# A four-layer graph network: the next graph's first layer inside the graph before it

## The diff under test

The projection of the next graph's nodes is made between the two attention layers, moved to SBUF (`lin0`), and put back into the accumulator by an identity matmul inside the second convolution. The maxima are transposed there too, and projected at the end of the iteration. The one-hots take the kinds' buffer, so ScalarE copies the next graph's kinds later. The gather buffer has 92 rows in place of 68, with other places for the tiles. The selection of tiles 3 and 4 goes from the start of the iteration into the loop over tiles of the first attention. The mask is made after the norm.

```diff
-FIRST = (0, 25, 50, 0, 25, 50, 14, 37)
-FREED = (-1, 0, -2, 1, 2, 3, 1, 2)
-GROWS = 68
+FIRST = (0, 25, 50, 68, 0, 12, 25, 34)
+FREED = (-2, 0, None, None, 1, None, 2, None)
+GROWS = 92
...
-        onehot = sb("onehot", [P, T, N], F16)
+        onehot = kinds[:, :, :].bitcast(F16)
+        lin0 = sb("lin0", [P, N], F32)
...
 # SyncE, iteration: order of the loads
                 if left >= 4:
-                    for t in range(3):
+                    for t in range(5):
                         load_adj(g + 4, t)
                 if left >= 1:
                     for t in range(3, 6):
                         load_kinds(g + 1, t)
-                if left >= 4:
-                    load_adj(g + 4, 3)
-                    load_adj(g + 4, 4)
-                if left >= 1:
+                    load_agg(g + 1)
                     for t in range(6, T):
                         load_kinds(g + 1, t)
-                    load_agg(g + 1)
...
 # ScalarE, projections
+                if more:
+                    act.wait_ge(half0_ps, g + 2)
+                    nc.scalar.copy(lin0[:, :], psA[:, :]).then_inc(half0_sb, 1)
 # ScalarE, iteration
-                if left >= 1:
-                    act.wait_ge(mask_ready, 3 * g + 3)
-                    for t in range(3):
-                        copy_kinds(g + 1, t)
                 elu(g, 1)
                 split(g, 1)
                 if left >= 1:
-                    for t in range(3, 6):
+                    act.wait_ge(mask_ready, 3 * g + 3)
+                    if left >= 3:
+                        act.sem_inc(act_turn, 1)
+                        act.wait_ge(lists_ps, g + 4)
+                        act.sem_inc(act_turn, 1)
+                    for t in range(6):
                         copy_kinds(g + 1, t)
                 elu(g, 2)
                 if left >= 1:
+                    move_aggT(g + 1)
                     for t in range(6, T):
                         copy_kinds(g + 1, t)
...
 # VectorE, attention1
-                along = [(5 + i % 2, i // 2) for i in range(2 * PASSES)]
+                along = [(first + i % 2, i // 2) for first in (3, 5) for i in range(2 * PASSES)]
...
-                        for tile, n in along[3 * t:3 * t + 3]:
+                        for tile, n in along[6 * t:6 * t + 6]:
 # VectorE, iteration
-                dve.wait_ge(kinds_sb, 8 * g + 8)
-                V.tensor_scalar(flat(mask[:, :, :]), flat(kinds[:, :, :]), 0.0, -BIG, ALU.is_le, ALU.mult).then_inc(mask_ready, 1)
-                if left >= 3:
-                    select(g + 3, o, (3, 4))
                 dve.wait_ge(x_in, 16 * g + 16)
-                if left >= 2:
-                    hand_over(g, q)
...
                 norm(q, left)
+                dve.wait_ge(kinds_sb, 8 * g + 8)
+                V.tensor_scalar(flat(mask[:, :, :]), flat(kinds[:, :, :]), 0.0, -BIG, ALU.is_le, ALU.mult).then_inc(mask_ready, 1)
+                if left >= 2:
+                    hand_over(g, q)
...
 # TensorE
+            def nodes_part(g, q):
+                pe.wait_ge(h0_ready, g + 1)
+                transposes(psB, flat(h0[q][:, :, :]), ident[:, :]).then_inc(h0T_ps, 1)
+                for h in range(2):
+                    nc.tensor.matmul(psA[:, COLS[h]], ones[0:1, :], b0_row[0:1, :], start=True, stop=False, skip_group_check=True)
+                pe.wait_ge(h0T_sb, g + 1)
+                for t in range(T):
+                    rows = slice(t * P, (t + 1) * P)
+                    last = nc.tensor.matmul(psA[:, rows], aggT[:, rows], w0[:, 0, :], start=False, stop=False, skip_group_check=True)
+                last.then_inc(half0_ps, 1)
+            def nodes_again(g):
+                pe.wait_ge(half0_sb, g)
+                for h in range(2):
+                    nc.tensor.matmul(psA[:, COLS[h]], ident[:, :], lin0[:, COLS[h]], start=True, stop=False, skip_group_check=True)
+            def turn_maxima(g):
+                pe.wait_ge(agg_in, 16 * g + 16)
+                for h in range(2):
+                    transpose_half(psC, flat(hn[:, :, :]), h).then_inc(aggT_ps, 1)
+            def maxima_part(g):
...
 # TensorE, conv, after the last matmul into psD
+                if following:
+                    nodes_again(g + 1)
+                    turn_maxima(g + 1)
                 for h in range(2):
                     pe.wait_ge(hc_ready, 4 * g + 2 * n + h + 1)
                     transpose_half(psB, hcT, h).then_inc(hc_ps, 1)
 # TensorE, iteration
-                project(g, 1)
+                if left >= 1:
+                    nodes_part(g + 1, 1 - q)
+                project(g, 1, more=left >= 1)
...
-                conv(g, 1)
+                conv(g, 1, following=left >= 1)
+                if left >= 1:
+                    maxima_part(g + 1)
```

More of the change, by code:

```diff
@@ L194, in gnn_stack @@
         lin0_ps = sem("lin0_ps")
+        h0T_sb = sem("h0T_sb")
+        half0_ps = sem("half0_ps")
+        half0_sb = sem("half0_sb")
+        lists_taken = sem("lists_taken")
         mask_ready = sem("mask_ready")
@@ L310, in _ @@
                 load_adj(0, t)
-                load_kinds(0, t - 1)
-            load_kinds(0, T - 1)
             load_adj(1, 0)
@@ L322, in _ @@
             load_x(1, 1)
+            for t in range(3, 6):
+                load_kinds(0, t)
             load_agg(0, first=True)
+            for t in range(6, T):
+                load_kinds(0, t)
             def iteration(g, q, left=4):
@@ L328, in iteration @@
                         load_kinds(g + 1, t)
-                if left >= 3:
-                    load_adj(g + 3, 5)
-                    load_adj(g + 3, 6)
                 if left >= 2:
@@ L336, in iteration @@
                 if left >= 3:
-                    load_adj(g + 3, 7)
+                    for t in range(5, T):
+                        load_adj(g + 3, t)
                 if left >= 2:
@@ L411, in gather_tile @@
                 slots = SLOTS[t]
-                if t < 6 and not (first and t < 3):
+                if FREED[t] is not None and not (first and FREED[t] <= 0):
                     pool.wait_ge(reduced, 8 * g + FREED[t])
@@ L468, in _, with projections @@
         def _(act):
-            def projections(g, layer):
+            def projections(g, layer, more=False):
                 for h in range(2):
@@ L566, in split, with move_h0T, move_aggT @@
                         nc.scalar.copy(parts[:, k, COLS[h]], (rest, tmp)[k - 1][:, COLS[h]]).then_inc(part_sb, 1)
-            def iteration(g, q, left=4):
+            def move_h0T(g):
                 act.wait_ge(h0T_ps, g + 1)
-                nc.scalar.copy(hT[:, :], psB[:, :]).then_inc(hT_sb, 1)
+                nc.scalar.copy(aggT[:, :], psB[:, :]).then_inc(h0T_sb, 1)
+            def move_aggT(g):
                 for h in range(2):
@@ L573, in iteration @@
                     nc.scalar.copy(aggT[:, COLS[h]], psC[:, COLS[h]]).then_inc(aggT_sb, 1)
+            def iteration(g, q, left=4):
                 if left >= 1:
@@ L587, in iteration @@
                 if left >= 1:
+                    move_h0T(g + 1)
                     normalise_x(g, q, 2)
-                projections(g, 1)
+                projections(g, 1, more=left >= 1)
                 if left >= 2:
@@ L631, in _ @@
             nc.scalar.mul(conv_negb[:, :], conv_b[:, :], -1.0)
-            for t in range(T):
-                copy_kinds(0, t)
             act.wait_ge(norm0_ready, 2)
             normalise0(1, 1)
+            move_h0T(0)
+            act.wait_ge(lists_ps, 3)
+            act.sem_inc(act_turn, 1)
+            for t in range(6):
+                copy_kinds(0, t)
+            move_aggT(0)
+            for t in range(6, T):
+                copy_kinds(0, t)
             with act.Fori(0, (B - 4) // 2) as pair:
@@ L817, in hand_over @@
                 dve.sem_inc(dve_turn, 1)
+                dve.wait_ge(lists_taken, g + 1)
                 V.tensor_copy(order[q][:, :, :], listed[:, :, :]).then_inc(lists_ready, 1)
@@ L1024, in iteration @@
                 if left >= 3:
-                    step(list_nodes(g + 3, listed))
+                    list_nodes(g + 3, listed).then_inc(lists_taken, 1)
                 if left >= 4:
@@ L1084, in _ @@
             select(3, 1, (0, 1))
-            step(list_nodes(2, listed))
+            list_nodes(2, listed).then_inc(lists_taken, 1)
             select(3, 1, (2,))
@@ L1117, in transpose_half, with project @@
                 return last
-            def project(g, layer):
+            def project(g, layer, more=False):
                 weight = (w1, w2T)[layer]
@@ L1125, in project @@
                 for h in range(2):
-                    pe.wait_ge(hT_sb, 9 * g + 4 * layer + h + 2)
+                    pe.wait_ge(hT_sb, 8 * g + 4 * layer + h + 1)
                     last = nc.tensor.matmul(psC[:, COLS[h]], score_w[:, 2 * layer, :], hT[:, COLS[h]], start=True, stop=True)
@@ L1133, in project @@
                     straight(g, 0)
+                if more:
```

(30 more changed lines are left out.)

## The computation

```python
h = relu(layernorm(x)); x = x + L0(adj, h)   # max over the first 25 neighbours, then relu([h, agg] @ W + b)
h = relu(layernorm(x)); x = x + L1(h, adj)   # attention, softmax over axis 1, then elu
h = relu(layernorm(x)); x = x + L2(h, adj)   # attention, softmax over the last axis
h = relu(layernorm(x)); x = x + L3(h, adj)   # two convolutions over the edges with adj == 1, elu after each

# L0
vals, idx = top_k(where(adj != 0, -arange(N), -inf), 25)
agg = max over s of h[idx[:, s]]             # -inf where the edge is not valid
agg = where(degree <= 25, maximum(agg, 0), agg)
out = relu(concatenate([h, agg]) @ W + b)
```

## The kernel as it stood

| | |
|---|---|
| median of 3 runs | 1722.05 us (1720.49 to 1725.93) |
| profiled execution | 1720.8 us, span 1719.1 us |
| TensorE matmul busy | 1051.7 us (61%) |
| VectorE busy | 1255.9 us (73%) |
| ScalarE busy | 674.3 us (39%) |
| GpSimd busy | 1081.6 us (63%) |
| indirect gathers (line 396) | 976, 1012.9 us busy, 380.7 us idle before them |
| VectorE reductions (line 827) | 64, 222.4 us busy, 67.7 us idle before them |

### Profiler output for the unedited kernel

How to read it: one execution, slowest core, us unless ns; L and a number is a source line. 1 busy time by engine, 2 the same in 40 slices (tenths; PEclk the granted TensorE clock), 3 DMA queues, 4 the chain that set the end, 5 groups by cost and what they waited for, 6 DMA issues and landing times.

```text
span 1719.1 us, 20458 instructions
## 1 busy us (share of the span) xinstructions
PE 1051.7 (61%) x6118; PEld 691.8 (40%) x6118; DVE 1255.9 (73%) x3516; ACT 674.3 (39%) x1112; POOL 1081.6 (63%) x1056
## 2 busy tenths in 40 slices
PE   0000004836875776757883788568758876877777
PEld 0000003426442644445442745364427443744373
DVE  6895689689878996799769986895467446733472
ACT  2000000534534542544453544345345435542543
POOL 0077777777677757776777767776777777740000
PEclk9999999868977887968896897788788878887889
DMA  6242335223452235231723154224422432230000
GB/s 207 76 138 73 95 99 178 65 52 82 154 161 52 83 113 186 64 88 57 236 65 84 48 168 143 52 58 119 123 51 63 120 111 50 51 104 13 1 1 13
DMA packets 95531, 158.82 MB, mean 92 GB/s; under 512 B 20326, under 2 KB 62316, under 8 KB 95340
## 3 DMA queue, kind: packets, MB, share of 16 engines
q0 software_dynamic: 33280, 68.22, 16.1%
q1 hardware_dynamic: 62060, 88.62, 15.4%
HBM read 144.18 MB, written 12.58 MB: 91 GB/s over the span
## 4 chain that ended last, share of the span: by engine, by line
PE 32%; DVE 30%; POOL 15%; issue 12%; ACT 8%; DMA 2%; SPq 1%; POOLq 0%; DVEq 0%; ACTq 0%
POOL gath L396 15%; PE psA L1149 7%; DVE best L827 4%; PE psB L1246 3%; DVE score L858 3%; DVE stats L680 3%; PE psA L1214 3%; ACT hn L534 2%; DVE found L780 2%; PE psB L1116 2%; PE psA L1180 2%; PE psD L1180 2%; DVE top L778 2%; PE psC L1127 2%; PE psA L1224 1%
## 5 line engine op out<-in xcount | busy, mean ns | idle before, releaser
L396 POOL DMA_INDIRECT gath<-h_rows,order x976 | 1012.9, 1038 | 380.7 <-issue 300.4
L827 DVE TENSOR_REDUCE best<-gath 128x128 f32<-128x3200 f32 (+3 forms) x64 | 222.4, 3490 | 67.7 <-DMA gath<-h_rows,order 67.2
L1116 PE MATMUL psB<-ident,hn 128*128 128x128 f32 x192 | 53.3, 435 | 253.3 <-ACT hn L534 230.6
L495 ACT ACTIVATE prob<-score,negmax 128x1024 f32<-128x1024 f32 x128 | 147.0, 1148 | 129.2 <-DVE negmax L858 70.9
L1149 PE MATMUL psA<-mask,score 128*128 128x512 bf16 x768 | 168.8, 380 | 0.0
L534 ACT ACTIVATE hn<-xs,shift,root 128x128 f32<-128x128 f32 x168 | 66.9, 480 | 218.6 <-DVE shift L693 218.6
L1116 PEld LDWEIGHTS psB<-ident,hn 128*128 128x128 f32 x192 | 34.3, 217 | 267.7 <-ACT hn L534 243.5
L1214 PE MATMUL psA<-gn,probT 128*128 128x128 f32 x1024 | 134.6, 290 | 0.0
L1246 PE MATMUL psB<-prob,gz 128*128 128x512 f32 x256 | 123.5, 610 | 13.1 <-ACT gz L505 13.1
L1214 PEld LDWEIGHTS psA<-gn,probT 128*128 128x128 f32 x1024 | 129.2, 206 | 0.7
L1190 PE MATMUL psC<-exactly,before_bf 128*128 128x208 bf16 x8 | 2.3, 286 | 204.5 <-DVE exactly L795 204.5
(11 more groups left out here) (164 smaller groups left out, 2361.7 us busy)
## 6 DMA issues: line engine op xcount, KB each, us to landing
raw<-in_adj_dram SPq DMA_DIRECT2D x64, 512.0 KB, 5.0
kraw<-in_adj_dram SPq DMA_DIRECT2D x64, 512.0 KB, 4.3
gath<-h_rows,order POOLq DMA_INDIRECT x976, 2.6
h<-in_x_dram SPq DMA_DIRECT2D x8, 512.0 KB, 9.8
h_rows<-h SPq DMA_DIRECT2D x8, 512.0 KB
xs<-in_x_dram SPq DMA_DIRECT2D x8, 512.0 KB, 4.2
hn<-agg_rows SPq DMA_DIRECT2D x8, 512.0 KB, 6.6
out_dram<-xs SPq DMA_DIRECT2D x8, 512.0 KB, 3.2
```

What stands on the lines that cost most here:

```text
L396: return nc.gpsimd.indirect_dma_start(out=dst, out_offset=None, in_=h0_rows[q][:, :], in_offset=bass.IndirectOffsetOnAxis(ap=order[q][:, t ...
L495: nc.scalar.activation(prob[:, t % 2, :], score[:, t % 2, :], ACT.Exp, bias=negmax[:, t:t + 1], scale=-1.0, accum_out=total[:, t:t + 1]).t ...
L827: V.tensor_reduce(out=best[:, t, :], in_=rows.rearrange("p (s c) -> p c s", c=C), axis=AX_X, op=ALU.max).then_inc(reduced, 1)
L1116: last = nc.tensor.transpose(dst[:, t * P:(t + 1) * P], src[:, t * P:(t + 1) * P], ident[:, :])
```

## Forecast, written ahead of the run

The prediction took the circle of GpSimd's gathers and VectorE's reductions to bound the steady graphs; 16.5 us from three steady graphs, 3 from the next two and 12.5 from the last make 32: 1722 - 32 = 1690 us, range 1672 to 1708.

## Timing with the edit

Change in run time: -1.6%.

The kernel takes 1692.3 us (median of 4 runs, 1689.05 to 1693.86) against 1721.27 us for the kernel before in the same comparison: the ratio is 0.9835, 95% interval 0.9816 to 0.9855. That is 29.0 us less, where 32 were forecast. The profiled execution took 1691.0 us, its span is 1689.2 us.

What follows compares the result with a forecast made beforehand.

Steps and rivals of the forecast that it cites:

- The last graph: Final graph of the kernel, with no gathers behind it: forecast to gain about 12.5 us.
- the locked circle and its cap: GpSimd's gathers and VectorE's reductions wait on each other; VectorE's earlier arrival meets tile 2's gathers, keeping 5.5 of 10 us.
- what can be kept per steady graph: At tile 2's reduction: some 5.5 us kept in each of three graphs, 16.5 us together.
- the 185.4 us: Period claimed for the steady stretch, 717.79 less 532.36.
- how much sooner VectorE comes: VectorE's arrival at tile 1's reduction: forecast about 10 us sooner, from an 18.5 us stretch between graphs less added work.
- The maxima and the kinds: At the end of each graph: added turning of the maxima and later copies of the kinds, forecast to cost some 5 us.
- The passes moved into the first attention's loop: 24 selection passes moved into that loop, whose pace TensorE sets: forecast to cost another 3 or 4 us.
- the gather buffer's 92 rows: Forecast to help little, since GpSimd waits for the scatter of the last tile, in the same order as before.
- Graphs 5 and 6: The two graphs after the steady ones, with less selection and nearly bound by gathers: forecast to gain 3 us together.

## Review

### Why the prediction was right, and which of its steps were not

**The main cause.** The kernel became 29.0 us faster, and this has two parts. The last graph gives some 11.8 of them: with its first layer alone put back into its own iteration, the kernel took 1704.1 us in place of 1692.3. The graphs before give only about 17, because from the scatter of a graph's last tile on, the 68 indirect gathers that GpSimd makes for tiles 0 to 2 of the next graph, and not VectorE, now set the time. Two edits, alone and together, show it: removing 5.6 us of idle TensorE from the end of the graphs left the time at 1691.6 us; with ten gathers of tile 0 left out it was 1661.7 us, and there the same removal took off 21.0 us more (1640.7).

**Right: the locked circle and its cap.** The prediction said that GpSimd's gathers and VectorE's reductions wait for one another in a circle, and that VectorE would come to the reductions sooner and then stand at tile 2's gathers, which restart only after the last scatter. After the change VectorE waits there in each of graphs 1 to 7, 1.7 to 11.0 us, where the kernel before waited in graph 1 only (3.5 us), and the gathers' share of the chain that ended last rose from 15% to 38%.

**Mis-sized: what can be kept per steady graph.** The prediction kept 5.5 us in each of three graphs (2 to 4), 16.5 us together; the traces show 1.7, 1.8 and 3.4, together 6.9. Its term took the gathers to be as fast as before. But the last gather of tile 2 was issued 2.4 us later after the last scatter (means of three graphs 91.5 and 89.0 us). VectorE's second mask of 2.27 us had come so much sooner that it fell among these gathers, and a gather that meets it takes about 3 us, not 0.94. With the mask put behind the reduction of tile 1 the kernel took 1686.9 us, 5.4 us less, and the gain came in the two steady graphs where the mask then missed tile 2's gathers (2.9 and 1.4 us). Two readings were also off, and cost little. The prediction took the gather at 717.79 for tile 2's, but that is the first of tile 3; tile 2's last is at 716.54, and with a landing of 3.8 us, as measured after the change, the room up to the reduction at 725.65 is 5.3 us, not 5.5. And the 185.4 us were taken between the last gather of tile 2 in one graph (532.36) and the first of tile 3 in the next, so they are no period; the last scatters stand 182.9 to 185.4 us apart there, and the sum does not use the figure.

**Wrong: how much sooner VectorE comes.** The prediction had 10 us: 13.5 saved at the start of the graph (18.5 less some 5 for turning the maxima and the later kinds), less 3 or 4 for the 24 selection passes moved into the loop of the first attention. In graph 3 VectorE began tile 1's reduction 89.5 us after the last scatter (711.14 less 621.60) where it had been 93.6: 4.0 us. The maxima and the kinds cost next to nothing: TensorE went from the convolution to `lin0`, to the maxima and on with no idle time above 0.2 us. What cost was a wait that the prediction had not counted: ahead of the second convolution TensorE waits until VectorE has read the sorted lists out of PSUM, 5.63 us idle. And the four matmuls after it took 3.69 us, not 1.88, at a lower granted clock, as these stretches of after show; the last row is the kernel before, around the same four matmuls (columns: length, then busy us and instructions of TensorE, its weight loads, VectorE, ScalarE and GpSimd, then the granted clock):

```profile
631.00:637.40 6.40, 0.86 (x4) 0.46 (x3) 6.31 (x16) 2.62 (x5) 4.88 (x6) 0.50 0.59 209
637.40:642.00 4.60, 4.51 (x9) 1.82 (x10) 4.60 (x20) 3.24 (x4) 3.40 (x4) 0.61 0.43 125
642.00:652.00 10.00, 10.00 (x47) 4.49 (x44) 1.53 (x4) 3.14 (x3) 7.56 (x8) 1.00 0.96 334
...
635.80:638.00 2.20, 2.20 (x8) 0.92 (x7) 2.20 (x6) 0.58 (x1) 1.59 (x3) 1.00 0.22 71
```

The clock was at half (0.50, 1.2 GHz) while TensorE idled and still at half when it began again, and back at 1.00 (2.4 GHz) from 642.00 on; in the kernel before, the same four matmuls had 1.00. The Trainium skill (TensorE: Matmul & The Clock Gate, Part 1: The HAM clock gate) says that the array is throttled by default and that activity releases it; the rise from 0.50 to 1.00 agrees. The idle wait is not what lowered the clock: it was at 0.50 from 631.00, and the wait begins at 631.87. With the wait put later the clock fell too (0.50 from 633.00 to 636.00), and the same four matmuls took 3.12 us. What lowered it stays open. The passes moved into the first attention's loop cost less than forecast: from the first score to the mask it took 29.6 us, against 28.5 before. Wrong as it was, this step moved the time little, as the gathers' cap stood 2.1 us behind it: with the wait put later the kernel took 1691.6 us in place of 1692.3, and VectorE's wait for tile 2 grew from 2.08 to 7.46 us.

**Right: the gather buffer's 92 rows.** They were forecast to help little. GpSimd's gathers had waited for freed rows 0.9 us in the whole kernel; now it is 0.3 us. No run has this edit alone.

**The sum.** The last graph was forecast at 12.5 us and measured 11.8 when its first layer alone was put back (11.0 in that run's last stretch; 14.4 between the traces before and after). Graphs 5 and 6 were forecast at 3 together and gave 4.7, graph 7's gathers 0.6. That the forecast of 1690 us came within 2.3 us is also luck: in the traces 9.6 us too many for the steady graphs stand against 1.9 too few in the last stretch (which takes 174.0 to 180.2 us in runs that leave it as it is), 2.4 in graphs 1 and 5 to 7, and 3.2 us ahead of graph 0's last scatter, which were not forecast. Most of these 3.2 us are one gather of graph 0's tile 7: it took 3.61 us in the kernel before (at 245.78) and 0.95 us after the change (at 246.29). With the last graph put back it took 3.60 us again, though nothing in that stretch differs from after, and graph 0's last scatter was at 260.56. Why it is long in one run and short in another stays open.

### What to carry to other kernels

Where two engines feed each other in a circle, take work off the arc that ends last; work taken off the parallel arc is kept only up to the other arc's end, and the rest becomes a wait. So find that slack before sizing the gain: here it was VectorE's arrival at tile 2's reduction less the landing of tile 2's gathers, some 5 us in the kernel before, where 13.5 us were to be taken off. The part without a partner, here the last graph, gives nearly its full share (some 11.8 of 12.5 us). And put a new wait ahead of what needs it, not ahead of the stage that holds it, even where it costs nothing yet: it cost 21 us as soon as the gathers got shorter.

### What the runs showed of the hardware

VectorE's mask (bf16 to bf16 in SBUF, 8192 per partition, 2.27 us) holds up the indirect DMA that GpSimd is issuing at that time. In graphs 2 to 4 of before, of after and of the run with the mask moved, each of the 27 masks meets a gather of 2.5 to 3.05 us, where a gather alone takes 0.94; and when one of the masks was moved in the program the long gather moved with it. The Trainium skill (SBUF — State Buffer, Who interferes with whom) says that VectorE in a two-port mode, which such a `tensor_scalar` can enter, and GpSimd exclude each other for a whole instruction. The lengths here agree: 0.94 and most of 2.27. VectorE's `tensor_reduce` of 5.57 us at 711.14 left the gathers beside it at 0.94 and 0.95 us. The masks are not all: in after, behind graph 0, 22 more gathers took 1.7 to 2.0 us, each beside the second attention's score operation of 1.2 us on VectorE, which takes both inputs from SBUF; no run moved one of those.
